# Gated cross-attention with a routed feed-forward on one core: when the next batch's maxima, shifts, queries and statistics stand inside a batch's twelve steps

### What is the reference?

```python
xn = _ln(x, ln1_s, ln1_b)                  # x: layer-normed tokens (16, 56, 128)
cn = _ln(context, lnc_s, lnc_b)            # (16, 1500, 128)
q = xn @ Wq;  k, v = split(cn @ Wkv, 2)    # 16 heads of 64
k, v = concat(null_key, k), concat(null_value, v)
attn = softmax(einsum('bhid,bhjd->bhij', q / 4, k))
x = x + tanh(g_xattn) * _ln(einsum('bhij,bhjd->bhid', attn, v) @ Wo, lno_s, lno_b)
x = x + tanh(g_ffn) * moe(_layernorm(x))   # each token through the expert of its largest router score
```

### Which lines change?

It does four things in every batch.

1. The 21 maxima stand three in each of steps 0 to 6 (before: two in step 0, three in steps 1 to 6, one in step 7). On VectorE all three now stand ahead of the step's `sub`.
2. mneg moves from step 8 to step 6, and the shifts from steps 8 (TensorE) and 9 (ScalarE) to step 7 on both.
3. The query products of batch b + 2 move from steps 10 and 11 to the end of step 8. On ScalarE both copies to qh stand one after the other in step 9, one joined copy of 896 elements to nullrow in step 10; VectorE makes ql ahead of its step-10 `sub`, and waits for `qhi_done` where it waited for `null_done`. In step 11 Af is copied between the exponential and its fp16 copy; before it stood behind both.
4. The twelve BN_STATS of batch b + 3 stand six in step 7 and six in step 8; before six stood in step 9 and three in each of steps 0 and 1 of the next batch.

TensorE also takes `pv` of step 10 behind the scores of that step, where it stood ahead of them. Waits follow: the first maximum waits for `null_done` too, and the projection waits for `null_done` of both halves.

```diff
-        MAXIMA = {0: (0, 1), 1: (2, 3, 4), 2: (5, 6, 7), 3: (8, 9, 10), 4: (11, 12, 13), 5: (14, 15, 16),
-                  6: (17, 18, 19), 7: (20,)}
+        STATS = {7: range(0, HC), 8: range(HC, NC)}
...
+            def queries_null(n):
+
+                act.wait_ge(null_in, 16 * n)
+                act.wait_ge(qlo_done, 2 * n + 2)
+                act.activation(nullrow[0:1, :].rearrange("o (a r) -> o a r", a=2), X[0:1, :, 0:HR], ACT.Identity,
+                               scale=1.0 / W_SCALE, bias=rowbias[0:1, 0:1]).then_inc(null_done, 2)
...
                     if exp_slot:
                         exps(*ahead(b, c), p if c + 2 < NC else np_)
-                    if shifts_early:
-                        shifts(nb, np_)
-                    if queries_early:
-                        queries(b + 2, p, c - 10)
+                    if c == NC - 1 and f["main"] and f["prep"]:
+                        a_copy(b, f["tail"])
                     if exp_slot:
                         exps_hi(*ahead(b, c))
-                    if c == 9 and not f["main"]:
+                    if c == 7 and f["prep"]:
                         shifts(nb, np_)
+                    if c == 9 and f["znext"] and f["main"]:
+                        act.wait_ge(sim_done, NC * b + NC)
+                        query_hi(b + 2, p, 0, X[:, 0, 0:HR])
+                        query_hi(b + 2, p, 1, X[:, 1, 0:HR])
+                    if c == 10 and f["znext"] and f["main"]:
+                        queries_null(b + 2)
...
-                    if c == NC - 1 and f["main"] and f["prep"]:
-                        a_copy(b, f["tail"])
...
                     if f["prep"]:
-                        for j in MAXIMA.get(c, ())[:2]:
+                        for j in range(3 * c, min(3 * c + 3, NMX)):
                             reduce(nb, np_, j)
-                    if c == 8 and f["prep"]:
+                    if c == 6 and f["prep"]:
                         dve.wait_ge(mx_red, NMX * (nb + 1))
...
-                    late = c == 10 and not f["y"]
-                    if c >= 10 and f["znext"] and not late:
-                        queries(b + 2, p, c - 10)
-                    if c == 9 and f["load"]:
-                        context_stats(b + 3, 1 - p, range(HC), 16 * ((b - p) // 2 + 2 + p) if isinstance(b, int)
+                    if c == 10 and f["znext"] and f["main"]:
+                        queries(b + 2, p, 0)
+                        queries(b + 2, p, 1)
...
+                    if c in STATS and f["load"]:
+                        context_stats(b + 3, 1 - p, STATS[c], 16 * ((b - p) // 2 + 2 + p) if isinstance(b, int)
                                       else (b - p) * 8 + 32 + 16 * p)
                     if (f["main"] and c + 2 < NC) or (f["prep"] and c + 2 >= NC):
                         sub(*ahead(b, c))
...
-                    if f["prep"]:
-                        for j in MAXIMA.get(c, ())[2:]:
-                            reduce(nb, np_, j)
-                    if c < 2 and f["main"]:
-                        if f["znext"]:
-                            context_stats(b + 2, p, range(HC + 3 * c, HC + 3 * c + 3), None)
...
-                if c == 8 and part == 2:
+                if c == 7 and part == 1:
                     pe.wait_ge(mneg_done, nb + 1)
...
-                if c == 10 and part >= 1 and f["znext"]:
-                    queries(b + 2, p, part - 1, True)
+                if c == (8 if f["main"] else 10) and part == 2 and f["znext"]:
+                    queries(b + 2, p, 0, True)
+                    queries(b + 2, p, 1, True)
...
-                    if c == 10 and f["main"]:
-                        pv(b, c, p, f["tail"], 0)
-                        pv(b, c, p, f["tail"], 1)
...
                     if c == NC - 1 and f["y"]:
                         if f["znext"]:
-                            pe.wait_ge(qlo_done, 2 * b + 5)
+                            pe.wait_ge(null_done, 2 * b + 6)
```

More of the change, by code:

```diff
@@ L732, in body @@
                         act.activation(b1T[:, :], A[:, 1, 0:E * FC], ACT.Copy).then_inc(b1_copied, 1)
-                    if c == 10 and f["znext"] and not queries_early:
+                    if c == 10 and not f["main"]:
                         queries(b + 2, p, 0)
@@ L977, in take_y, with queries, low_half @@
                                          ALU.add).then_inc(y_done, 2)
-            def queries(n, p, j, banks=X):
-                dve.wait_ge(null_done, 2 * n + j + 1)
+            def queries(n, p, j, banks=X, early=False):
+                if early:
+                    dve.wait_ge(null_done, 2 * n + j + 1)
+                else:
+                    dve.wait_ge(qhi_done, 2 * n + j + 1)
+                low_half(n, p, j, banks)
+            def low_half(n, p, j, banks):
                 dve.scalar_tensor_tensor(ql[:, p, j * HR:(j + 1) * HR], banks[:, j, 0:HR], rowmask[:, 0:1],
@@ L1021, in body @@
                                           negate=True).then_inc(mneg_done, 1)
[L1022 to L1026 removed]
+                    if c == 10 and f["znext"] and f["main"]:
+                        queries(b + 2, p, 0)
+                        queries(b + 2, p, 1)
+                    if c == 11 and not f["main"]:
+                        queries(b + 2, p, 1, early=True)
+                    if c in STATS and f["load"]:
+                        context_stats(b + 3, 1 - p, STATS[c], 16 * ((b - p) // 2 + 2 + p) if isinstance(b, int)
                                       else (b - p) * 8 + 32 + 16 * p)
@@ L1029, in body @@
                         sub(*ahead(b, c))
-                    if f["znext"] and late:
-                        queries(b + 2, p, c - 10)
-                    if f["prep"]:
-                        for j in MAXIMA.get(c, ())[2:]:
-                            reduce(nb, np_, j)
-                    if c < 2 and f["main"]:
-                        if f["znext"]:
-                            context_stats(b + 2, p, range(HC + 3 * c, HC + 3 * c + 3), None)
+                    if c == 10 and not f["main"]:
+                        queries(b + 2, p, 0, early=True)
                     if f["group"]:
@@ L1054, in body @@
                         take_y(b, 0)
-            queries(0, 0, 0, S[:, 2:4, :])
-            queries(0, 0, 1, S[:, 2:4, :])
+            queries(0, 0, 0, S[:, 2:4, :], early=True)
+            queries(0, 0, 1, S[:, 2:4, :], early=True)
             for b in (-1, 0, 1):
@@ L1250, in aux @@
                 nb, np_ = b + 1, 1 - p
-                if part < len(MAXIMA.get(c, ())):
-                    j = MAXIMA[c][part]
+                if c < 7:
+                    j = 3 * c + part
                     blk, t = divmod(j, RT)
@@ L1259, in aux @@
                             pe.wait_ge(qlo_done, 2 * nb + 2)
+                            pe.wait_ge(null_done, 2 * nb + 2)
                         else:
@@ L1269, in aux @@
                         value_step(4 + j // 2)
-                if c == 8 and not f["main"] and part == 1:
+                if c == 7 and not f["main"] and part == 0:
                     value_step(14)
                     value_step(15)
-                if c == 8 and part == 2:
+                if c == 7 and part == 1:
                     pe.wait_ge(mneg_done, nb + 1)
@@ L1313, in body @@
                             aux(b, p, c, part, f)
-                        if f["main"] and c != 10 and not experts and part < 2:
+                        if f["main"] and not experts and part < 2:
                             pv(b, c, p, f["tail"], part)
```

2 lines of the change are left out of this document (removed).

### What did one profiled run look like?

The page is one execution under the profiler, slowest core; times in us unless marked ns, Lnnn a source line. Parts: engine busy times, 40 slices in busy tenths (PEclk is TensorE's granted clock), DMA queues, the critical chain, the costliest instruction groups (busy, mean ns, idle before and its releaser), DMA issues.

```text
span 747.9 us, 14835 instructions
## 1 busy us (share of the span) xinstructions
PE 696.9 (93%) x5041; PEld 396.2 (53%) x5041; DVE 570.1 (76%) x1001; ACT 509.6 (68%) x650; POOL 388.7 (52%) x462
## 2 busy tenths in 40 slices
PE   3698989999989998999899989998999899899997
PEld 2454444455544544454445444544454445468886
DVE  4976878787877786878787878787878675877776
ACT  1416676767676766676767676767676767687895
POOL 6654567773727372737373737273737235656200
PEclk9759999999999999999999999999999999999999
DMA  5825091726080606060616061616121201010000
GB/s 158 176 68 56 1 124 43 123 44 85 26 84 25 84 25 84 25 81 28 74 34 82 27 75 34 81 27 79 29 43 25 42 26 57 26 27 2 12 4 14
DMA packets 73992, 40.33 MB, mean 54 GB/s; under 512 B 61309, under 2 KB 68501, under 8 KB 73957
## 3 DMA queue, kind: packets, MB, share of 16 engines
q1 hardware_dynamic: 73525, 39.77, 32.8%
q10 hardware_dynamic: 432, 0.10, 0.1%
HBM read 26.65 MB, written 0.52 MB: 36 GB/s over the span
## 4 chain that ended last, share of the span: by engine, by line
PE 68%; ACT 12%; DVE 11%; issue 5%; DMA 2%; POOL 1%; ACTq 0%; SPq 0%; DVEq 0%; POOLq 0%
PE S L1208 23%; PE A L1228 21%; PE X L1266 9%; ACT S L675 5%; ACT PP L680 4%; PE S L1365 4%; PE A L1382 3%; DVE mx L1006 3%; DVE PP L961 2%; DMA raw<-ctx_dram 2%; PE X L1382 1%; DVE st L999 1%; ACT nullrow L703 1%; PE X L1276 1%; PE A L1151 1%
## 5 line engine op out<-in xcount | busy, mean ns | idle before, releaser
L675 ACT ACTIVATE S<-S,mb 125x896 f32<-125x896 f32 x192 | 187.7, 977 | 168.8 <-PE S L1208 168.8
L961 DVE TENSOR_TENSOR PP<-S,PP 125x896 f16<-125x896 f32 x192 | 209.3, 1091 | 98.5 <-ACT PP L680 92.6
L1006 DVE TENSOR_REDUCE mx<-X 128x1 f32<-128x500 f32 x336 | 212.1, 669 | 11.7 <-PE X L1266 9.7
L1228 PE MATMUL A<-PP,z_hi 125*128 125x448 f16 x768 | 206.4, 353 | 3.5 <-ACT Af L759 3.5
L680 ACT ACTIVATE PP<-S 125x896 f16<-125x896 f32 x192 | 175.2, 912 | 4.9
L1266 PE MATMUL X<-zTh,qh 128*128 128x500 f16 x336 | 134.5, 406 | 17.9 <-DVE ql L982 11.6
L1228 PE MATMUL A<-PP,z_lo 125*128 125x448 f16 x384 | 121.7, 353 | 0.0
L1228 PEld LDWEIGHTS A<-PP,z_hi 125*128 125x128 f16 x768 | 74.5, 98 | 75.5 <-ACT Af L759 5.8
L1208 PE MATMUL S<-qh,zTh 128*128 128x448 f16 x384 | 104.6, 354 | 1.7 <-DVE PP L961 1.7
L1208 PE MATMUL S<-qh,zTl 128*128 128x448 f16 x384 | 104.0, 352 | 0.0
L1208 PE MATMUL S<-ql,zTh 128*128 128x448 f16 x384 | 104.0, 353 | 0.0
(11 more groups left out here) (202 smaller groups left out, 1185.5 us busy)
## 6 DMA issues: line engine op xcount, KB each, us to landing
raw<-ctx_dram SPq DMA_DIRECT2D x16, 750.0 KB
Rb<-r_scratch SPq DMA_DIRECT2D x16, 448.0 KB, 3.5
wst<-in_w_dram SPq DMA_DIRECT2D x16, 256.0 KB, 3.0
early<-in_Wkv_dram SPq DMA_DIRECT2D x2, 512.0 KB, 14.2
early<-in_Wq_dram SPq DMA_DIRECT2D x1, 512.0 KB, 5.6
Wo_s<-in_Wo_dram SPq DMA_DIRECT2D x1, 512.0 KB, 11.7
zTh<-z_hi SPq DMA_TRANSPOSE x32, 3.7
zTl<-z_lo SPq DMA_TRANSPOSE x32, 3.8
```

Source lines behind the costliest of these rows:

```text
L675: act.activation(s, s, ACT.Exp, bias=mb[:, p, c:c + 1]).then_inc(e_done, 1)
L961: dve.tensor_tensor(Pl[:, k, :].rearrange("p (a r) -> p a r", a=2), S[0:CK, 2 * (c % 2):2 * (c % 2) + 2, 0:HR], Ph[:, k, :].rearrange("p ( ...
L1006: dve.reduce_max(mx4[:, np_].rearrange("q k t -> q (k t)")[:, j:j + 1], X[:, j % 2, 0:KB], AX).then_inc(mx_red, 1)
L1228: ins = mm(A[:, a, 0:HR], z[:, p, c, :], q[:, k, a * HR:(a + 1) * HR], start=(c == 0 and n < 2), stop=(c == NC - 1 and n >= 4))
```

### How fast was the old version?

| | |
|---|---|
| median of 3 runs | 753.14 us (749.33 to 753.48) |
| profiled execution | 749.7 us, span 747.9 us |
| mean granted TensorE clock | 0.978 |
| PE busy | 696.9 us (93%) |
| DVE, ACT, POOL busy | 570.1 us (76%), 509.6 us (68%), 388.7 us (52%) |

### What was expected?

TensorE, busy 93% of the span, bounds the kernel, so only its waits can be won. Gains of 14.7 (maxima steps) and 2.5 (ends without projection), 17.2 us, from the profiled 749.7 give 732.5, stated as 733; range 724 to 744.

### Did it help?

Faster: a run takes 2.4% less time than it did.

The changed kernel takes **734.41 us**, the median of three runs (734.22 to 734.94), against 753.14; the ratio is 0.9764, 95% interval 0.9731 to 0.9796. The forecast was 733. The profiled execution is the one at 734.41, with a span of 732.6 and a mean granted clock of 0.977.

A forecast was written before the change was run, and what follows sets the result against it.

The forecast's parts named there:

- Steps 1 to 6: Maxima steps of batches 1 to 13: nothing waits, every step takes 2.92 us; 14.7 us gained.
- rival A: Maxima steps: VectorE becomes the bound, mean step 3.02 us, 7.8 us of the gain stay away, 740 us; chance 0.13.
- Statistics, shifts, mneg: Steps 7 and 8: the moved statistics, shifts and mneg cost nothing; the statistics have 1.2 us of cover.
- Rival D: Steps 7 and 8: statistics slowed beside GpSimd's normalising delay scores two steps on; 34 us, 767 us; chance 0.06.
- Ends without projection: Eight batch ends: wait for ql goes, waits of 0.67 and 1.21 us come; 0.32 us less each, 2.5 us.
- T11 to T1: Stretch from the start of a batch's step 11 to the start of the next batch's step 1.
- Rival B: Batch ends: ScalarE's chain is longer than its rows, 0.1 us more per link, 745.5 us; chance 0.10.
- E: Time from which the batch's end is counted: end of the row of step 9's last score product.
- Ends with projection: Batch ends with projection: it waits 0.25 us for nullrow, near the 0.35 in step 0 that goes; nothing gained.
- SyncE's queue: Raw load, turn of z and nullrow's transfer: loads come in time, the turn is not moved; cost nothing.
- Batches 0 and 14, clock, rest: Both batches and the tail left at nothing, between 1 us gain and loss; one 1.7 us clock fall left in.
- rival C: Ends without projection: the clock falls at every one, seven more pay 1.7 us, 11.9 us, 744.5 us; chance 0.05.

The follow-up runs named there:

- Experiments 1 and 2: Changed kernel with the statistics back at their old places, 746.06 us; changed kernel with the third reduction of steps 0 to 5 behind the subtraction, 744.44 us.
- Number 3: Changed kernel with ScalarE's emptying of Af behind the copy of chunk 1 in step 11, as before the change: 731.34 us.
- Number 9: Changed kernel with the null row made by VectorE and one expert's split moved from batch 1 to batch 14: 726.39 us.
- 11: Changed kernel with the null row on VectorE, Af emptied behind the copy of chunk 1 and one expert's split moved from batch 1 to batch 14: 724.32 us.
- number 10: Changed kernel with the null row on VectorE and Af emptied behind the copy of chunk 1: 721.53 us.
- number 7: Changed kernel with the null row on VectorE, experts' splits ahead of the wait for Rb and first reduction ahead of the last subtraction: 727.67 us.
- 8: Changed kernel with null row on VectorE, experts' splits ahead of Rb's wait, first reduction ahead of last subtraction, Af emptied behind chunk 1's copy: 727.99 us.
- 5: Changed kernel with GpSimd's splitting of two experts' weights in batch 1 moved ahead of its wait for Rb: 736.24 us.

### Why was the prediction right?

**Steps 1 to 6: right.** Every such step is 2.91 to 2.92 us in batches 1 to 13, save one. Experiments 1 and 2 show that it hangs on both the moved statistics and the order of the reductions, and that VectorE's round is 2.77, not 2.87. So rival A is out.

**Statistics, shifts, mneg: right.** No wait stands ahead of the scores of steps 9 and 10; steps 7 to 10 are 10.92 in every batch up to 13. Rival D is out: the 168 BN_STATS took 273 to 291 ns, and those at 342.25 ran beside GpSimd's normalising of the attended sums:

```profile
341.52 2.08 POOL L475 TENSOR_TENSOR An<-Af,Rb 128x896 f32<-128x896 f32 x1 [10.53 <-DMA Rb<-r_scratch]
```

The Trainium skill ("Advanced Engine Details and Errata", section GPSIMD Details) says that GpSimd conflicts with VectorE instructions that have two SBUF inputs or run in a two-port mode; BN_STATS has one input, and the trace agrees with these 273 to 291 ns.

**Ends without projection: mechanism right, 1.0 us too much.** Each wait stands where it was forecast, and all starts agree within 0.1 us. I predicted 0.32 less for each of eight, 2.5 us. Of that 0.21 came in steps 7 to 10: it is the third maximum's own 0.22, moved to step 0. T11 to T1 stayed at 7.16, against 7.17 in five ends of before, 8.37 in the one with the clock's fall, and 7.03 and 7.04 in the first two, which the earlier trace rows don't show; without the fall the eight together are 0.18 longer than before. The whole gain of these ends is so 8 x 0.21 - 0.18 = 1.5 us. Even here little was won: ScalarE's chain had set these ends before, and a new order of it sets them still. Rival B is out as a price: the copy of chunk 1 stands at E + 7.49, not behind 8.5. Its reason held in small: the joined null row takes 0.09 us more than I had given it.

**Ends with projection: mis-sized.** T11 to T1 rose by 0.61 at each of six, or 0.40 with what steps 7 to 10 gave, where I had costed nothing: this is the term that failed. The wait for nullrow costs 0.48 and not 0.25, and step 0 behind a projection is 3.18 and not 2.92: 0.48 + 0.26, less the 0.35 of before, makes up the 0.40. The rows of batch 6's end, ACT, PE and DVE:

```profile
315.62 0.98 ACT L705 ACTIVATE nullrow<-X,rowbias 1x896 f32<-1x896 f32 x1
```

```profile
316.66 0.26 PE L1302 MATMUL X<-Mh,Anh 128*112 128x128 f16 x1 [0.27 <-ACT nullrow L705]
...
319.38 0.54 PE L1217 MATMUL S<-qh,zTh 128*128 128x448 f16 x2
...
320.75 0.40 PE L1276 MATMUL X<-zTh,qh 128*128 128x500 f16 x1
```

```profile
319.12 1.09 DVE L967 TENSOR_TENSOR PP<-S,PP 125x896 f16<-125x896 f32 x1 [2.27 <-ACT PP L679]
320.12 0.28 DVE L982 SCALAR_TENSOR_TENSOR y_s<-X,NVb 112x128 f32 x1
```

The projection starts at E + 5.95 (E is 310.71 here), where I had 5.77. Half of the difference is the joined null row: its next instruction starts 0.89 behind it, where I took 0.80 from Af's row. The other half is that I took that start for the row's end, which lies 0.09 later.

In step 0 the first maximum stands ready at 320.52 and starts at 320.75. It waits for take_y, the instruction that writes y_s and empties the maximum's bank; take_y stands in VectorE's queue behind the late `sub` and ends at 320.40. From there to the product it took 0.35 us, 0.24 before (327.82 to 328.06, batch 7); TensorE's queue has one more wait to work off there, the new one for `null_done`. Number 3 confirms the link: there that `sub` starts 0.94 us ahead of the step instead of 0.26, and the step is 2.92. I had let the projection cover ScalarE's chain and had not followed its last link on VectorE.

**SyncE's queue: one wait not foreseen.** The turn of z's second half for batch 2 did not move (issued at 143.7 before, 143.3 now), but its reader did: maximum 14 stands in step 4 instead of step 5. In batch 2, behind two experts' splits, it came before the transfer: 1.1 us. Number 9 shows the cause by taking it away.

**Batches 0 and 14, clock, rest.** Batches 0 and 14 gave 2.3 us where I left nothing: steps 1 to 6 of batch 0 gave 1.6 and batch 14 gave 1.5, while step 0 of batch 0 cost 0.8. The one fall of the clock inside the batches of before, 1.7 us that the sum left in, is gone: the changed kernel's profiled run shows 1.00 in every stretch of 10 us from 60 to 610 us. So rival C is out here, with waits of 0.52 and 0.98 at eight ends. The short pauses that the Trainium skill describes ("TensorE: Matmul & The Clock Gate", section on the second failure mode, PSUM-queue cycling) would have let the clock swing, and the trace does not agree at these ends, with 1.00 behind all of them. From T0 of batch 15 to the end it took 123.8 to 124.6 us in the changed kernel and all variants but 9 and 11, against 123.5 before; that was not taken apart.

Not counted were gains of 2.3 (batches 0 and 14), 1.7 (clock) and 1.3 (steps 7 to 10 of the six batches with projection), and losses of 3.7, 1.1, 1.0, 0.5 and 1.1: 5.3 against 7.4. They nearly cancel, and 734.4 against 733 looks better than its terms: that the total came so close is in part luck.

### What carries over to other kernels?

Where two engines are near the same period, compare the full round of the second one (here 2.77 of 2.92) with the step, and place anything else where it has no such round. A copy that is joined or moved on the engine whose chain sets the end is paid in full at every end; ask first which engine waits there, and give it the copy (0.98 us moved to VectorE gave 11 us over 14 ends). Idle time ahead of a wait is only free if nothing behind it in that queue is due soon: look up what stands behind it, and in which batch it is shortest.

### What did the runs show of the hardware?

The granted clock fell behind some long waits of TensorE and not behind others. Behind waits of 0.52 to 0.98 us at the ends no fall shows; behind 1.72 (number 10, batch 2) and 2.75 (number 7) the pairs of products still took 0.54 us; behind 2.84 (number 3), 3.40 (8), 3.46 (5), 3.50 (9) and 3.67 (11) they took up to 0.95 for some 3 us or more, one pair 0.75 us behind the other instead of 0.38: the lower of the two levels, 1.2 GHz instead of 2.4. The granted clock of number 9 is 0.75 between 610 and 615 us:

```profile
610.00:615.00 5.00, 3.57 (x13) 1.66 (x14) 4.86 (x9) 1.90 (x2) 0.00 (x0) 0.75 0.00 0
```

(busy PE, PEld, DVE, ACT, POOL, then clock, DMA share, GB/s). In the kernel before it fell behind waits of 1.36 and 0.45 at one of the eight ends and not at the seven others. With the fall behind it the wait of 2.84 us cost two steps 5.94 + 4.60 - 2 x 2.92 = 4.7 us. And 896 elements of one partition, read across two banks, cost ScalarE 0.98 us and VectorE 1.07, no less than the instructions on 896 elements of 125 or 128 partitions (0.89 to 1.09).
